# The order of loads and stores on the sync engine in the last stage of a gated attention block

## The diff under test

The program of the sync engine in the last stage is written anew. The transfers, their sizes, the condition of each, the slots and the work of all other engines stay; their order in the one queue becomes another. Before, a batch's refills of slots for pairs 4 to 7 (`feed_late`) stood behind the wait for the residual, the load of the source, the wait for the result, its store and the reload of x1. After, the refills for pairs 4 and 5 stand ahead of these; the one for pair 6 stands between the store and the wait for its landing, and the one for pair 7 behind the reload of x1.

```diff
@@ -1395,46 +1395,42 @@
                 settle(sp, t)
                 load_gates(i, j)
 
-            def feed(i):
-                for j in range(SLOTS - 1):
-                    gates_of(i, j)
-                sp.wait_ge(gated, STEPS * i)
-                settle(sp, t)
-                load_heads(i, 1)
-                gates_of(i, SLOTS - 1)
-                sp.wait_ge(residual_done, i)
-                settle(sp, t)
-                load_src(i)
-
-            def feed_late(i):
-                for j in range(SLOTS, PAIRS):
-                    gates_of(i, j)
-
-            def heads_next(i):
-                sp.wait_ge(gated, STEPS * i + STEPS // 2)
-                settle(sp, t)
-                load_heads(i + 1, 0)
-
-            def finish(i):
-                store(i)
-                sp.wait_ge(stored, 16 * i + 16)
-                settle(sp, t)
-                load_x1(i + 1)
-
-            feed_late(0)
-            heads_next(0)
-            feed(1)
-            feed_late(1)
-            heads_next(1)
+            def during(i, residual=True, result=True, more=True):
+
+                gates_of(i, SLOTS)
+                gates_of(i, SLOTS + 1)
+                if residual:
+                    sp.wait_ge(residual_done, i)
+                    settle(sp, t)
+                    load_src(i)
+                if result:
+                    store(i - 2)
+                gates_of(i, SLOTS + 2)
+                if result:
+                    sp.wait_ge(stored, 16 * i - 16)
+                    settle(sp, t)
+                    load_x1(i - 1)
+                gates_of(i, SLOTS + 3)
+                if more:
+                    sp.wait_ge(gated, STEPS * i + STEPS // 2)
+                    settle(sp, t)
+                    load_heads(i + 1, 0)
+                    for j in range(SLOTS - 1):
+                        gates_of(i + 1, j)
+                    sp.wait_ge(gated, STEPS * i + STEPS)
+                    settle(sp, t)
+                    load_heads(i + 1, 1)
+                    gates_of(i + 1, SLOTS - 1)
+
+            during(0, False, False)
+            during(1, True, False)
             with sp.Fori(2, B - 1) as i:
-                feed(i)
-                finish(i - 2)
-                feed_late(i)
-                heads_next(i)
-            feed(B - 1)
-            finish(B - 3)
-            feed_late(B - 1)
-            finish(B - 2)
+                during(i)
+            during(B - 1, more=False)
+            store(B - 2)
+            sp.wait_ge(stored, 16 * (B - 1))
+            settle(sp, t)
+            load_x1(B - 1)
             store(B - 1)
             sp.wait_ge(stored, 16 * B)
```

## The computation

```python
go = _gate(x, Wsel_o)                                  # 16 heads x 8 experts, top 2 kept
src2 = jnp.einsum('bhsp,bhse,hepd->bsd', o, go, Wo)    # gated output projection
src = src + src2                                       # residual
src = _ln(src, ln1_g, ln1_b)
src2 = jax.nn.relu(src @ W1 + b1) @ W2 + b2
src = src + src2
src = _ln(src, ln2_g, ln2_b)
x = x + jnp.tanh(g_ffn[0]) * src
```

## Where the time went without the edit

| what | before |
|---|---|
| median of three runs (lowest, highest) | 3474.91 us (3470.61, 3475.25) |
| profiled execution: time, span | 3471.68 us, 3469.9 us |
| granted TensorE clock, mean share of full | 0.961 |
| PE busy over the span | 2951.2 us (85%) |
| DVE busy | 2526.8 us (73%) |
| ACT busy | 1766.9 us (51%) |
| POOL busy | 1425.4 us (41%) |
| gate rows: transfers, size, median from issue to landing | 256, 512.0 KB, 15.0 us |
| residuals of the last stage (L1525), first and last start | 2502.0 us, 3438.3 us |

### One profiled run, no edit

The page is one execution under the profiler, slowest core; times in us unless marked ns, Lnnn a source line. Parts: engine busy times, 40 slices in busy tenths (PEclk is TensorE's granted clock), DMA queues, the critical chain, the costliest instruction groups (busy, mean ns, idle before and its releaser), DMA issues. The chain is left out here.

```text
span 3469.9 us, 71851 instructions
## 1 busy us (share of the span) xinstructions
PE 2951.2 (85%) x23536; PEld 2011.6 (58%) x23536; DVE 2526.8 (73%) x5110; ACT 1766.9 (51%) x4393; POOL 1425.4 (41%) x2306
## 2 busy tenths in 40 slices
PE   5888888888788888888888888887798898898897
PEld 3666666666444444444444444444687787777776
DVE  5667667667678777777777787776777776766774
ACT  5667667667355555555555555555343333333332
POOL 2323233233466566666666665666011111121112
PEclk9999999999999999999999999999899999999998
DMA  2111111110000000000000000001976785776762
GB/s 86 43 38 34 35 38 41 35 34 29 28 26 18 26 26 23 23 26 23 26 17 26 20 24 26 26 23 35 219 177 145 168 183 134 178 165 143 180 154 67
DMA packets 89457, 239.66 MB, mean 69 GB/s; under 512 B 9856, under 2 KB 55552, under 8 KB 72960
## 3 DMA queue, kind: packets, MB, share of 16 engines
q1 hardware_dynamic: 89344, 238.00, 27.4%
HBM read 206.51 MB, written 31.46 MB: 69 GB/s over the span
## 5 line engine op out<-in xcount | busy, mean ns | idle before, releaser
L136 PE MATMUL c_acc<-output_weights,expert_weights 128*128 128x256 f16 x6144 | 727.4, 281 | 96.3 <-DVE expert_weights L1496 96.3
L136 PE MATMUL b_shared<-expert_weights,b_srcT 128*128 128x512 f16 x3072 | 727.2, 387 | 67.0 <-ACT b_gateT L1127 37.7
L136 PEld LDWEIGHTS c_acc<-output_weights,expert_weights 128*128 128x128 f16 x6144 | 617.8, 101 | 189.2 <-DVE expert_weights L1496 100.5
L1592 ACT CAST expert_weights<-c_gated 128x1024 f16<-128x1024 f32 x256 | 259.1, 1012 | 653.9 <-DVE c_gated L1489 385.4
L827 POOL TENSOR_TENSOR b_partial<-b_mixed 128x256 f32<-128x256 f32 x512 | 378.3, 746 | 485.3 <-DVE b_mixed L964 469.8
L136 PEld LDWEIGHTS b_shared<-expert_weights,b_srcT 128*128 128x128 f16 x3072 | 290.0, 100 | 434.4 <-ACT b_gateT L1127 42.2
L964 DVE TENSOR_TENSOR b_mixed<-b_shared,b_gate 128x512 f32<-128x512 f32 x512 | 348.3, 685 | 191.4 <-PE b_shared L136 177.7
L300 POOL TENSOR_SCALAR a_probs<-a_probs,a_inv_sum 128x256 f32<-128x256 f32 x512 | 240.7, 484 | 562.2 <-DVE a_inv_sum L357 560.8
L1489 DVE TENSOR_TENSOR c_gated<-expert_weights,c_headsT 128x1024 f32<-128x1024 f32 x256 | 326.0, 1274 | 174.5 <-DMA expert_weights<-gateT_scratch 163.3
L1496 DVE TENSOR_TENSOR expert_weights<-c_gated,expert_weights 128x1024 f16<-128x1024 f32 x256 | 312.0, 1219 | 97.8 <-ACT expert_weights L1592 95.1
L1098 ACT CAST b_probsT<-b_turned 128x512 f16<-128x512 f32 x256 | 150.0, 586 | 337.1 <-PE b_turned L1212 337.1
(11 more groups left out here) (131 smaller groups left out, 4962.5 us busy)
## 6 DMA issues: line engine op xcount, KB each, us to landing
expert_weights<-gateT_scratch SPq DMA_DIRECT2D x256, 512.0 KB, 15.0
headsT_scratch<-b_headsT SPq DMA_DIRECT2D x64, 256.0 KB, 2.4
c_headsT<-headsT_scratch SPq DMA_DIRECT2D x32, 512.0 KB, 16.4
a_raw_next<-in_b_weights SPq DMA_DIRECT2D x16, 656.0 KB, 3.9
b_raw_next<-in_c_wo SPq DMA_DIRECT2D x16, 512.0 KB, 3.8
a_x_in<-in_x SPq DMA_DIRECT2D x16, 256.0 KB, 3.4
a_ctx_raw<-in_ctxT SPq DMA_DIRECT2D x16, 256.0 KB, 3.6
a_mask<-in_mask SPq DMA_DIRECT2D x16, 256.0 KB, 2.6
```

What stands on the lines that cost most here:

```text
L136: mm = nc.tensor.matmul(out, lhs(a), rhs(b), start=(first and n == 0), stop=(last and n == len(PASSES) - 1))
L1592: nc.scalar.copy(scaled[:, n % DEEP, HI].rearrange("p e s -> p (e s)"), gated_heads[n % 2][:])\
```

## Expected

TensorE was taken to bound the last stage, about 62 us a batch. From 3475 us, 96 for the long stop and 25 for slow restarts gave 3354, raised to 3358 us for late refills; range 3338 to 3395.

## Timing with the edit

Change in run time: -2.4%.

The changed kernel takes 3391.93 us (median; 3387.77 to 3392.92) against 3473.11 us before: a ratio of 0.9764, with a 95% interval of 0.9747 to 0.9781. It is 81 us faster, inside the stated range, but near its upper end and 34 us above the forecast.

A forecast was written before the change was run, and what follows sets the result against it.

The forecast's parts named there:

- The main cause: Last stage: fifth and sixth refills of a batch, stuck behind waits for residual and result, make VectorE and then TensorE wait.
- some 20 us: Sync engine, last stage: how much earlier the fifth and sixth refill of a batch would be issued.
- late refills: Last stage: a few us given back for refills still coming late, with a batch at about 54 us.
- The long stop: TensorE, last stage: its wait for low halves of the scaled heads should go in all fifteen batches, 96 us.
- The slow restart of TensorE: Products after each long stop run slow, 1.4 us to 2.5 us a batch; this should go, 25 us over fifteen.
- The other waits: Last stage: waits at the transposes of h1 and at the stage's start and end were to stay.
- feared the transfer engines: Last stage: some 10.2 MB a batch needs an estimated 46 to 50 us at 206 GB/s, near the 54 us batch.
- The strongest way to a slower kernel: Early refills delay store and x1 reload, seventh and eighth refill come late, stop moves to steps 12 to 14; about 3490 us.

## Looking back

### Why the prediction was right in its cause and 34 us short in its sum

The main cause is the early issue of two refills a batch. The gate rows for the fifth and sixth pair of heads can be reloaded as soon as the slots of the first two pairs have been used, but the sync engine sat in the waits for the residual and the result; in the batch looked at it issued them at 2883.73, 29 and 24 us after the two slots had come free (the prediction said some 20 us). VectorE, and behind it TensorE, then stopped at step 7 of every batch from the third on. With these two refills alone moved ahead of the residual the kernel took 3386.8 us, the same as the whole change (3391.93, against 3473.11 before), and TensorE's wait for the low halves of the scaled heads fell from 96.3 to 11.5 us. The prediction named this cause, and it held.

Its sum was 3475 - 96 - 25 = 3354 us, raised to 3358 for late refills. Term by term:

- The long stop, put at 96 us in fifteen batches. One of the fifteen, 10.1 us, lies in the first batch, where the stage begins; the changed kernel still has it (10.0 us). The fourteen others, one in each batch from the third on, are 4.31 to 7.12 us long and sum to 86.2 us in the timeline, and these went. Mis-sized by 10 us: the total of a row of waits was taken without looking where each of them stood.
- The slow restart of TensorE behind each stop, put at 25 us. The fourteen groups of 24 products behind the stops took 4.09 to 5.30 us instead of 2.78, together 28.2 us too long. The term was 3 us low.
- The other waits, all taken to stay as they were. Those at the transposes of h1 did (15.1 us before, 15.8 after). What was missing is a wait that grew: TensorE's loop over two batches jumps back five times, and each jump cost 2.14 to 2.81 us of idle time before and 7.56 to 8.06 after. That is 39.2 instead of 12.3 us, and the slow products behind the pauses came to 8.9 us instead of 1.7. This is the step that failed, a term that the sum put at nothing: some 34 us given back.

Together: 86.2 + 28.2 - 26.9 - 7.2 = 80.3 us, against 81.2 measured. Closer agreement is not to be looked for: the two profiled executions enter the stage 5.4 us apart (first product of the stage at 2434.52 and 2439.91), although nothing ahead of it was changed. That the time still lies within the stated 3338 to 3395 us is in part luck: the one loss that the sum allowed for, refills that still come late, did not occur, and the one that did occur, 34 us, used up nearly all the room above the forecast.

That the jump is the place was shown by writing out TensorE's loop in the changed kernel: the pauses were gone and it took 3346.97 us, 45 us less, close to the 39.2 + 8.9 of the pauses and the slow products less 5.1 of waiting that came back at the transposes of h1. That traffic makes it long was shown from the other side: 2 MB of extra loads around the batch boundaries of the kernel before, with no refill moved, raised its pauses to 5.05 to 5.65 us, at the jumps and nowhere else (3485.27 us). The trace has what it waits for: two packets of the instruction queue, 16 KB each, come at every such jump, and TensorE goes on 3 to 4 us after the second. In the kernel before, with the transfer engines at a share of 0.23, the first is seen 0.7 us after the last group of products has started; in the changed kernel, with a share of 1.03 in the window ahead of it, 5.7 us after. The Trainium skill says on its page "Runtime: NRT & Kernel Launch", section "Instruction fetch mechanics", that a taken branch whose target isn't in the small window of instructions at hand has to fetch that page by DMA before it can go on. The trace agrees: packets of 16.4 KB (1.46 MB in 89 over the kernel before) on the instruction queue at each of these jumps, and no pause at the boundaries without a jump.

The prediction feared the transfer engines for another reason, that gate rows would come late at a higher load. They did not: VectorE's wait for them fell from 163.3 to 31.1 us, all of it in the first batch, although the stage's transfer share rose from 0.70 to 0.76. The strongest way to a slower kernel was to be that the early refills delay the result's store and the reload of x1, and with them the later refills. The two early refills did not do that: with them alone GpSimd's wait for x1 was 34.2 us, against 33.4 before. It rose to 93.5 us only with the refill for pair 6 put ahead of the reload too, and that cost nothing, as the two kernels take the same time; the later refills still came in time.

The 12 us of pauses in the kernel before cost it nothing: with its loop written out it took 3473.33 us, no less than with it, while the stop for the low halves grew from 96.3 to 108.0 us and the wait at the transposes of h1 from 15.1 to 20.8. They were free because the stop behind them ended when the gate rows landed, whenever TensorE had begun: with the pauses raised to 5.05 to 5.65 us by extra loads, the stops behind them were 2.65 to 3.18 us long, against 4.31 to 6.17. The change took that stop away, and with it what hid the pause.

What stays open is why one kind of traffic delays the fetch more than another: a first packet after 5.7 us under gate rows (share 1.03) and after 3.3 us under the extra weight loads (share 0.90). Gate rows went in larger packets, 6.5 KB in the mean against 4.1; whether that is the reason, no run shows.

### What to carry to other kernels

On a queue that takes its waits in program order, sort the transfers by the time at which their condition comes true; here it was enough to move the two that stood behind a wait they did not need. Before summing a stop that will go, look for smaller idle times between it and the stop before it: what was hidden in a long stop counts in full once it is gone. Where a loop's jump back is on the path of the busiest engine, try writing the loop out: that was worth another 45 us in the changed kernel, and nothing in the kernel before. Keeping the transfer engines quiet at the jump was not tried.

### What the runs showed that was not expected

- A jump back of TensorE's loop brought a pause of 2.1 to 2.8 us with nearly idle transfer engines (share 0.23 at the one looked at), 5.1 to 5.7 us under extra loads and 7.6 to 8.1 us under gate rows. All of it is put down to "issue" or to a releaser that had long been done; only the packets of the instruction queue tell what it is.
- After a pause of 7.9 us the clock was down as well: 0.50 was granted in its last 3 us (1.2 of 2.4 GHz), with no products running, and 0.84 in the 10 us behind it, where the first products ran slower. Behind the 2.81 us pause of the kernel before the window of 8 us shows 1.00. But a short pause is no safeguard: behind the one of 2.35 us the clock was 0.58 in the 4 us from 3060 on, and the 120 products took 14.93 us.
